# Row-maximum pass 20 half steps ahead instead of 24, transposition 3 half steps behind the split instead of 5

**Trace summary.** How to read it: one execution, slowest core, us unless ns; L and a number is a source line. 1 busy time by engine, 2 the same in 40 slices (tenths; PEclk the granted TensorE clock), 3 DMA queues, 4 the chain that set the end, 5 groups by cost and what they waited for, 6 DMA issues and landing times.

```text
span 353.4 us, 14787 instructions
## 1 busy us (share of the span) xinstructions
PE 283.1 (80%) x6274; PEld 172.1 (49%) x6274; DVE 262.3 (74%) x688; ACT 210.2 (59%) x457; POOL 100.4 (28%) x217
## 2 busy tenths in 40 slices
PE   2429669996899999999997878999979887988432
PEld 0202345563556554756664535666745545644221
DVE  4769857882887887787788797788639987653673
ACT  2202346872767677665776857666545866786443
POOL 8936305300553394154315000163201000100100
PEclk9999989996999999999999999999989999999655
DMA  7999940462161155305241500020550000000000
GB/s 215 265 215 137 260 83 4 136 109 47 36 147 51 49 158 130 94 2 144 42 109 53 132 2 2 20 94 2 121 78 2 5 3 2 19 5 2 0 17 17
DMA packets 24433, 26.58 MB, mean 75 GB/s; under 512 B 2864, under 2 KB 21680, under 8 KB 23600
## 3 DMA queue, kind: packets, MB, share of 16 engines
q1 hardware_dynamic: 24096, 25.51, 30.6%
q10 hardware_dynamic: 272, 0.13, 0.1%
HBM read 13.44 MB, written 9.96 MB: 66 GB/s over the span
## 4 chain that ended last, share of the span: by engine, by line
PE 52%; DVE 12%; ACT 11%; DMA 10%; issue 10%; SPq 4%; DVEq 0%; ACTq 0%
PE st L791 17%; PE sm L791 11%; PE pv L848 10%; PE side L791 10%; DMA qst<-q_scratch 5%; ACT probs L509 5%; DVE masked L628 3%; DMA q_scratch<-q_parts 2%; SPq L369 2%; DMA qst<-max_rows 2%; PE side L937 1%; DVE y L753 1%; DVE row_max L625 1%; DMA ctx_sb<-ctxT 1%; ACT k_f L536 1%
## 5 line engine op out<-in xcount | busy, mean ns | idle before, releaser
L509 ACT ACTIVATE probs<-st 128x512 f32<-128x512 f32 x256 | 138.7, 592 | 9.6 <-PE st L791 9.1
L791 PE MATMUL st<-qst,kst 128*32 128x256 bf16 x2048 | 105.3, 276 | 15.6 <-ACT probs L509 5.5
L791 PE MATMUL sm<-kst,qst 128*32 128x512 bf16 x1024 | 106.5, 397 | 10.9 <-DMA qst<-q_scratch 5.5
L625 DVE TENSOR_REDUCE row_max<-sm 128x1 f32<-128x512 f32 x128 | 83.8, 686 | 31.0 <-PE sm L791 29.8
L628 DVE CUSTOM_DVE_ANT_0 masked<-sm,mask_max 128x512 bf16<-128x512 f32 x128 | 85.9, 687 | 28.2 <-PE sm L791 25.7
L791 PEld LDWEIGHTS st<-qst,kst 128*32 128x32 bf16 x2048 | 56.5, 97 | 58.8 <-ACT probs L509 14.7
L848 PE MATMUL pv<-probs,vst 128*32 128x256 f32 x1024 | 81.5, 389 | 0.3 <-ACT probs L509 0.3
L791 PE MATMUL st<-mask_exp,id 128*32 128x512 bf16 x512 | 52.1, 383 | 6.7 <-ACT probs L509 5.8
L791 PEld LDWEIGHTS sm<-kst,qst 128*32 128x32 bf16 x1024 | 29.8, 97 | 28.6 <-DVE row_max L625 11.5
L476 POOL CAST max_parts<-row_max 128x8 bf16<-128x8 f32 x32 | 6.5, 202 | 117.9 <-DVE row_max L628 85.1
L848 PEld LDWEIGHTS pv<-probs,vst 128*32 128x32 f32 x1024 | 32.1, 112 | 11.4 <-issue 1.8
(11 more groups left out here) (121 smaller groups left out, 342.5 us busy)
## 6 DMA issues: line engine op xcount, KB each, us to landing
kst<-k_scratch SPq DMA_DIRECT2D x16, 384.0 KB, 5.4
k_scratch<-k_parts SPq DMA_DIRECT2D x8, 384.0 KB, 2.7
qst<-q_scratch SPq DMA_DIRECT2D x16, 192.0 KB, 5.3
k_scratch<-k_parts SPq DMA_DIRECT2D x8, 256.0 KB, 3.0
q_scratch<-q_parts SPq DMA_DIRECT2D x8, 192.0 KB, 2.6
kst<-minus SPq DMA_DIRECT2D x8, 128.0 KB, 8.5
qst<-zeros SPq DMA_DIRECT2D x16, 64.0 KB, 6.6
k_scratch<-k_parts SPq DMA_DIRECT2D x8, 128.0 KB, 3.5
```

The lines of the kernel that those rows point to most:

```text
L509: nc.scalar.activation(probs[step % NP][:, 2 * odd:2 * odd + 2, :], st[half % NST][:, :, :], ACT.Exp, scale=SCALES[layer]).then_inc(exp_do ...
L625: nc.vector.tensor_reduce(m_out, sm[count % 2][:, :], X, ALU.max).then_inc(max_taken, 1)
L791: ins = nc.tensor.matmul(out[c:c + 32], lhsT[:, c:c + 32], rhs, start=start, stop=stop)
```

**Old kernel.**

| | us |
|---|---|
| median of 3 runs | 351.18 (349.88 to 389.36) |
| the profiled execution | 355.18, span 353.4 |
| TensorE busy | 283.1 (80%) |
| VectorE busy | 262.3 (74%) |
| ScalarE busy | 210.2 (59%) |
| GpSimd busy | 100.4 (28%) |
| chain that ended last: TensorE, VectorE, ScalarE, DMA, issue | 52%, 12%, 11%, 10%, 10% |

**Task.**

```python
energy = jnp.einsum('nqhd,nkhd->nhqk', q, k)
attn = jax.nn.softmax(energy / jnp.sqrt(jnp.float32(D)), axis=3)      # layer 0
...
scores = jnp.einsum('bhqd,bhkd->bhqk', Q, K) / np.sqrt(D_K).astype(np.float32)
scores = jnp.where(mask == 0, -jnp.inf, scores)
attn = jax.nn.softmax(scores, axis=-1)                                # layer 1
out = jnp.einsum('bhqk,bhkd->bhqd', attn, V)
```

**Patch.** Two constants of the schedule. LEAD goes from 24 to 20 half steps: it moves the `sm` products and their reductions against everything else. `split_max` follows LEAD; `max_t`, the transposition with its copy and transfer, stands 1.5 steps (3 half steps) behind the split instead of 2.5 steps (5 half steps), which puts it 9 half steps ahead of the unit's first exp instead of 11. The first `st` product of the unit stands 2 half steps ahead of that exp, as before.

```diff
-LEAD = 24
+LEAD = 20
...
     for u in range(UNITS):
         add(KT * (u + 1) - LEAD / 2, "split_max", u, 0)
-        add(KT * (u + 1) - LEAD / 2 + 2.5, "max_t", u, 0)
+        add(KT * (u + 1) - LEAD / 2 + 1.5, "max_t", u, 0)
```

**Outcome.** New time over old: 1.0199, so slower.

The changed kernel took 358.94 us (median of 4 runs, 355.77 to 360.35). The kernel before took 352.23 us beside it. The ratio is 1.0199, 95% interval 1.0146 to 1.0252. The change made the kernel slower by about 2%: the interval lies clear of 1, but it leaves open on which side of 2% the loss falls. One of the four executions before took 389.36 us, and the ratio leaves it out.

What follows compares the result with a forecast made beforehand. It took TensorE, 93% busy, to bound the half steps once exps and row maxima run together, and VectorE to pace the opening. Terms -2.0 + 1.2 + 0.6 = -0.2 us on 351.2; predicted 350.8 us, range 347.5 to 354.0.

Steps and rivals of the forecast that it cites:

- The step that failed: Between split and transposition of a unit's maxima: a gap of three half steps, 2.0 us, should mostly cover the split.
- The front: Opening row-maximum pass: four score tiles fewer, worth 2.4 us, of which 2 us were counted at the wait at 50.11.
- The seven half steps to the use: Transposition to use of maxima: 4.7 us against 3.1 us needed; a few first-layer units wait, +0.6 us in sum.
- The end: End of the row-maximum pass: four score tiles return among exps at about 0.3 us each with overlap, +1.2 us.
- The other side: Maxima late in most of 16 first-layer units, 0.5 us each, giving 358.5 us; slower by over 2% had 5%.

**Why the prediction was wrong.**

The prediction was 350.8 us, within 347.5 to 354.0, as no change: 2.0 us won at the front, 1.2 us paid at the end, 0.6 us for maxima that come late. (Its terms add up to 351.0 us; the 0.2 us change nothing below.) Measured were 358.94 us.

**The step that failed.** When the row maxima of a unit (4 heads, 8 half steps) are reduced, GpSimd splits them into two parts and TensorE transposes these. The prediction said that a gap of three half steps between the two, 2.0 us, "should mostly cover the split". It counted the split as its own 0.4 us behind the last reduction and looked at none of what stands ahead of it on GpSimd. The change moves the split by four half steps inside its period of eight, to where GpSimd splits the keys or the queries of a coming block and adds the output bias. Such a split takes 0.67 + 0.40 + 0.67 us, the bias 0.72 us, and GpSimd takes its tasks in order. TensorE waited nine times at the transposition, 7.0 us in all, where it never waited before. This is the main cause of the measured 2%. With GpSimd's order alone changed, so that the maxima are split first in their half step, those waits were 0.3 us and the kernel took 353.49 us, ratio 0.9975 to the kernel before. With LEAD left at 24 and only split and transposition put where the change puts them, the waits were 8.7 us and the kernel took 358.58 us, ratio 1.0166.

Both parts of the cause, the place and the shorter gap, are needed for the full loss. With the gap of three half steps alone, at the old place of the split, 4.7 us were waited and the ratio was 1.0083. With LEAD 20 and a gap of five half steps there was no such wait at all; that kernel lost its 1.8% elsewhere, by waits for placed maxima of 14.0 us in all (4.3 before), 7.8 of them at one transfer.

The Trainium skill, page "Perfetto Trace Analysis", section "Sequencer Loop", tells how an engine's sequencer reads one instruction after the other, and that an engine instruction then waits for its semaphores. The trace agrees: at the unit whose transposition waited 1.10 us at 111.36, the split of 0.40 us sat behind four operations that it does not depend on.

**The front.** The prediction put 2 us of gain at the second wait for placed maxima (those that the transfer has put into `qst`), at the product that ended it at 50.11 before. It came at 49.41, so the gain was 0.7 us. Part of the reason is the same queue: the first transposition waited 0.79 us for its split. Another part is VectorE, in the timeline of after:

```profile
29.33 1.15 DVE L663 TENSOR_SCALAR xq<-res,moments,rstd 128x128 f32<-128x128 f32 x2 [1.90 <-POOL rstd L482]
```

With four score tiles fewer ahead of them, the second block's statistics are ready 3.3 us sooner than before (26.27 against 29.58), but the `rstd` that GpSimd makes of them only 1.4 us (29.29 against 30.67): GpSimd stood for 6.75 us at the bias before it until a load of constants had landed, and began it at 27.59 (28.04 before). VectorE waited 1.90 us, and the tiles behind it too. In the kernel before VectorE was still reducing tiles then. The wait on placed maxima itself went from 2.87 to 3.15 us. The prediction took the worth of a shorter opening tile by tile, 4 x 0.60 us, as if nothing else set its length. How the missing 1.3 us divide between the two parts was not measured.

**The seven half steps to the use.** The prediction allowed 0.6 us for maxima that come late in a few units of the first layer, as transposition and use now lie seven half steps apart instead of nine. One new wait of 1.72 us came, at 143.04. The transfer had been issued at 136.45, behind the reads of a block:

```profile
133.16 0.79 SPq L378 DMA_DIRECT2D kst<-k_scratch  x2
134.00 1.31 SPq L335 DMA_DIRECT2D qst<-zeros  x2
135.35 1.05 SPq L389 DMA_DIRECT2D qst<-q_scratch  x2
...
136.45 1.34 SPq L397 DMA_DIRECT2D qst<-max_rows  x2
...
143.04 0.40 PE L791 MATMUL st<-mask_exp,id 128*32 128x512 bf16 x4 [1.72 <-DMA qst<-max_rows]
```

Before, the same unit's maxima were issued at 132.50, ahead of the zeros and the queries. The mechanism was forecast, the size was three times too small, and it hit one unit, of the second, masked layer, and not several of the first.

**The end.** Four tiles back among the exps, as the row-maximum pass ends four half steps later, were put at 1.2 us. The units are counted from 0 to 31, and ScalarE's copy of each one's product with V marks its end. Between units 28 and 29, where the pass ends, the changed kernel lost 1.15 us against before, and two other kernels with LEAD 20 lost 1.16 and 1.26 us there. Two with LEAD 24 lost -0.28 and 0.08 us. So the four tiles cost what was forecast at that place. Over units 24 to 31 as a whole the changed kernel is level with before (-0.13 us) and the other four traces lie between -1.42 and 1.11 us, so the net size of this term is not settled.

**The other side.** The prediction's way to be slower gave 358.5 us, close to what was measured, but by late maxima in most units of the first layer. That its time fits is luck: the waits stand a stage earlier, at the split, and in both layers.

**What to carry to other kernels.**

When a task is moved along a software pipeline, list for every engine that it touches what stands ahead of it in that engine's order at the new place, not only the distance to its producer and its consumer. GpSimd, 28% busy, could hold up TensorE, 80% busy, because its work comes in bunches and the moved task landed behind them. Where the moved task is short and its data come earlier, it can go first in the queue: here that one line gave back 5.5 us, from 358.94 to 353.49.

A small transfer that is needed soon should be issued ahead of large ones, or be given time for them: behind the reads of a block it cost TensorE waits of 1.72 us in the changed kernel and of up to 7.8 us with five half steps to its use.

Before the differences of two traces along the span are read as the change's, compare the granted clock stretch by stretch. Here two stretches of the trace of before, at a mean clock of 0.76 and 0.91, had hidden part of what the changed kernels lose.

**What the runs showed of the hardware.**

A pair of transfers of maxima was used 2.7 us after its issue with no block read just ahead (39.16 to 41.89, before), and 6.6 us after it behind one (136.45 to 143.04, after). The Trainium skill, page "DMA: Bandwidth & Descriptors", section "Queues, rings and completion order", says that each DMA engine takes the descriptors of a ring in their order. That fits these traces, in which both kinds of transfer are issued by SyncE; no run here tells the order in the ring from the load on the DMA engines.

In the profiled execution of before, TensorE was busy for 2.00 of 4 us, and in the next 4 us the mean granted clock was 0.58, so most of them at the lower level of 1.2 GHz. Busy time by engine in the two stretches, with clock, DMA share and GB/s last:

```profile
258.00:262.00 4.00, 2.00 (x38) 0.95 (x36) 1.24 (x4) 1.96 (x4) 0.06 (x1) 0.99 0.64 110
262.00:266.00 4.00, 3.89 (x60) 2.40 (x64) 1.46 (x4) 1.43 (x3) 0.33 (x2) 0.58 0.02 4
```

This is where unit 24 came 13.9 us after unit 23, against 10.5 to 11.6 us in every other trace, also in that of the kernel that has LEAD 24 and only the gap of three half steps. Earlier in the same execution TensorE stood still for 2 us, and in the next 6 us the mean granted clock was 0.51, almost all at the lower level:

```profile
80.00:82.00 2.00, 0.00 (x0) 0.00 (x0) 0.00 (x0) 0.00 (x0) 0.00 (x0) 0.76 0.70 147
82.00:88.00 6.00, 5.67 (x67) 3.07 (x70) 2.50 (x4) 1.96 (x4) 0.39 (x2) 0.51 0.02 5
```

With LEAD 20 and the gap left at five half steps, TensorE stood still for 2 us too, near the same place, and the full clock was kept. Standing still for 2 us did not by itself bring the lower level:

```profile
84.00:86.00 2.00, 0.00 (x0) 0.00 (x0) 0.34 (x1) 0.17 (x1) 0.00 (x0) 1.00 0.50 102
86.00:92.00 6.00, 5.41 (x124) 3.73 (x124) 3.80 (x8) 3.58 (x9) 0.00 (x0) 1.00 0.01 3
```

A single trace can so hold a loss that is not the kernel's: the waits of one kind, counted in several traces, were the safer guide than the difference of two spans.
